# The attention layer of a four-layer graph kernel: rows kept in SBUF and softmax by windows of 64 tiles, instead of five chunks over DRAM

## The chip, the cores and the metric

The kernel runs on one core of a Trainium2 chip. PE is TensorE, DVE is VectorE, ACT is ScalarE, POOL is GpSimd and SP is SyncE, which only issues transfers. The metric is the device time of one execution in microseconds; less is better.

## The reference, cut to what matters

A graph of 6250 nodes with 128 features and 200000 edges, sorted by target node (`dst`), goes through four residual layers. The first three are untouched by the change. The last is a graph attention layer with four heads of 32 features:

```python
h  = relu(layernorm(x))
Wh = einsum('ni,hio->hno', h, W)                       # four heads
e  = leaky_relu(e_l[:, src] + e_r[:, dst], 0.2) + log(clip(edge_weight, 1e-8))
e_max     = segment_max(e.T, dst)                      # per target node and head
alpha     = exp(e.T - e_max[dst])
alpha_sum = segment_sum(alpha, dst)
out = segment_sum(alpha / (alpha_sum[dst] + 1e-8) * Wh[src], dst)
x   = x + out + bias
```

Each edge gathers a row of `Wh` by its source node, is weighted by its softmax weight and is added to its target node. The targets are heavily skewed to low node numbers, so one node's edges can be many.

## The kernel before, in words

The program has one instruction list per engine, written out by hand, with semaphores between them.

**Start and build.** Edges are cut into tiles of 128. GpSimd scatters flags and reads back which block of 128 nodes each tile belongs to, and from this VectorE makes a merged list of steps. In the build (L822 to L835 on ScalarE, L989 to L1002 on PE, L1369 to L1374 on VectorE) each of 4704 steps makes one-hot matrices, clears two columns of a PSUM bank with a tiny matmul (L997), adds a 128 x 300 product into the bank (L1002), and ScalarE copies the bank of the previous pair out (L835). PE and ScalarE load the bank numbers into registers every four steps.

**Three layers** multiply the node features by the adjacency, 49 blocks of 49 float32 matmuls each (L1036). The two linear stages after them work on groups of 7 blocks (L1092, L1102) and make `head_table` in DRAM: per node and head 32 values, a one and the left score.

**Attention.** The edges are laid out so that each of the 128 partitions holds a run of consecutive edges; the runs are cut into five chunks (`CHUNK_ITERS`, 30, 23, 18, 15 and 12 rounds of 16 tiles; 1568 tiles in all).
- `run_gathers` (POOL, L726): one indirect transfer per tile of 128 rows of 544 bytes, into a ring of 16 tiles, in halves of 8.
- `take_rows` (ACT, L901 to L915): waits for a half's rows, stores them to `edge_rows` in DRAM (L912), copies the left scores out, stages the next indices.
- `softmax` (DVE, L1624 to L1699): for a chunk, scans forward and backward over each partition's run, with the ends of the runs turned by PE (L1144, L1148), chained in four partitions and turned back. `exponentials` (ACT, L925) stands in ScalarE's program after the first two rounds of the next chunk's `take_rows`.
- `quad_sums`: for every four tiles SP loads the rows back from DRAM (L636, L638), DVE scales them (L1718), makes a one-hot (L1721), PE adds four products (L1164), DVE adds the result to the node block in SBUF (L1731). There are 636 such steps, in the order of chunks. The chunk's softmax is complete before its sums begin; a node that spans two chunks has its sum rescaled (L1699).
- `quads` (DVE, PE, SP) makes the tables for these steps after the third layer.

The order around the change is set by the order of each engine's list and the semaphores: POOL may gather a chunk ahead while DVE and PE sum the chunk before. Semaphores that bound it: `rows_stored`, `score_taken`, `idx_staged` for POOL, `alphas_ready` and `rows_stored` for SP.

Of the kernel before, what the change touches and what calls it, by code (L numbers as in the profile page):

```python
# [5 lines left out]
P = 128  # L6
N = 6250
E = 200000
D = 128
# [5 lines left out]
RING = 16  # L15
HALF = RING // 2
# [8 lines left out]
SPAN_ITERS = -(-E // (P * RING))  # L25
# [27 lines left out]

CHUNK_ITERS = (30, 23, 18, 15, SPAN_ITERS - 86)
NC = len(CHUNK_ITERS)

SPLIT = 2
SPAN = [RING * i for i in CHUNK_ITERS]
ITER0 = [sum(CHUNK_ITERS[:c]) for c in range(NC + 1)]
RUN0 = [RING * i for i in ITER0]  # L60
EDGE0 = [P * RING * i for i in ITER0]
E_PAD = EDGE0[NC]


QUAD = 4 * P
QUADS = [P * n // QUAD for n in SPAN]
QRING = 6
QBODY = 2 * QRING
QITERS = [-(-(n + BLOCKS - 1) // QBODY) for n in QUADS]
QSTEP0 = [QBODY * sum(QITERS[:c]) for c in range(NC + 1)]  # L70
QCOLS = 2 * P
assert max(QITERS) * QBODY <= QCOLS and all(n % 4 == 0 for n in SPAN)
REC = HEADS3 + 1
# [22 lines left out]
def build(nc, x, src, dst, edge_attr, edge_weight, w, out):  # L96
    ctx = ExitStack()
    with ctx:
# [6 lines left out]
        def dram(name, shape, dt=F32):  # L105
# [10 lines left out]
        right_edges = dram("right_edges", [E_PAD, HEADS3])  # L116
        edge_rows = dram("edge_rows", [E_PAD, ROW3])
        edge_records = dram("edge_records", [E_PAD, REC])
        quad_d = [dram(f"quad_{n}_d", [1, NC * QCOLS], I32) for n in ("block", "tile")]


        X = sb("X", [P, BLOCKS, D])
        H = sb("H", [P, BLOCKS, D])
        H2 = sb("H2", [P, BLOCKS, D])
        arena = sb("arena", [P, 20608])
# [13 lines left out]
        w_all = sb("w_all", [P, len(W_NAMES), D])  # L139
        W = {k: w_all[:, i, :] for i, k in enumerate(W_NAMES)}  # L140
        bias = {k: sb(f"b_{k}", [P, D]) for k in
                ("o", "rel", "self0", "neigh0", "layer0", "self1", "neigh1", "layer1", "agg", "out")}
# [24 lines left out]
        right0 = sb("right0", [P, NC, HEADS3])  # L167
        zeros = sb("zeros", [P, E_PAD // P * HEADS3 // 16])
        dst0 = sb("dst0", [P, NC], I32)
        carry = sb("carry", [P, 6, HEADS3])  # L170
        carry_in = sb("carry_in", [P, 2, HEADS3])
        shift = sb("shift", [P, HEADS3])
        factor = sb("factor", [P, HEADS3])
        chain = sb("chain", [HEADS3, 6, P])
        chain_out = sb("chain_out", [HEADS3, 4, P])
        chain_end = sb("chain_end", [HEADS3, 1])
        block_start = sb("block_start", [P, BLOCKS - 1])
        quad_last_i = sb("quad_last_i", [P, NC], I32)
        quad_last = sb("quad_last", [P, NC])
        quad_count = sb("quad_count", [P, NC])  # L180
        quad_base = sb("quad_base", [P, NC])
        quad_b = sb("quad_b", [P, 2, NC])
        quad_t = sb("quad_t", [P, 2, NC])
        quad_over = sb("quad_over", [P, 2, NC])
        quad_i = sb("quad_i", [P, 2, 2, NC], I32)
        seam_i = sb("seam_i", [P, NC - 1], I32)
        seam = sb("seam", [P, 3, NC - 1])
        seam_b = sb("seam_b", [P, NC - 1], I32)
        seam_place = w_all[:, 0:NC - 1, :]
        assert NC - 1 <= 4  # L190
        quad_rec = sb("quad_rec", [P, QRING, 4 * REC])
        quad_place = sb("quad_place", [P, 4, 4])

        Hflat = H[:, :, :].rearrange("p b f -> p (b f)")
        H2flat = H2[:, :, :].rearrange("p b f -> p (b f)")
        SM = max(SPAN)

# [10 lines left out]
        piece = carve(arena[:, :])  # L208
# [8 lines left out]
        piece = carve(arena[:, :])  # L217
# [6 lines left out]
        piece = carve(arena[:, :])  # L224
# [7 lines left out]
        piece = carve(arena[:, :])  # L232
        HT = piece(BLOCKS * ROW3).rearrange("p (b h f) -> p b h f", h=HEADS3, f=DH3 + 2)
        AGG = piece(BLOCKS * AGG_W).rearrange("p (b f) -> p b f", f=AGG_W)
        run_src = piece(E_PAD // P + RING).bitcast(I32)
        run_dst = piece(E_PAD // P + 2 * NC).bitcast(I32)
        logw = piece(E_PAD // P)
        right_b = piece(SM * HEADS3)
        piece = carve(H2flat)
        rows = piece(RING * ROW3).rearrange("p (r f) -> p r f", f=ROW3)  # L240
        quad_off = piece(NC * QCOLS).rearrange("p (c s) -> p c s", s=QCOLS)
        quad_row = piece(2 * NC * QCOLS).bitcast(I32).rearrange("p (i s) -> p i s", i=2)
        idx_stage = piece(RING).bitcast(I32)
        piece = carve(Hflat)
        record = [piece(SM * REC) for _ in range(2)]
        same_b, keep_b = piece(SM + 1), piece(SM + 1)
        piece = carve(arena[:, 0:BLOCKS * D])
        quad_rows = piece(QRING * 4 * ROW3).rearrange("p (s q f) -> p s q f", s=QRING, q=4)
        quad_onehot = piece(3 * 4 * P).rearrange("p (s q d) -> p s q d", s=3, q=4)
        fwd_b, bwd_b, dst_b = piece(SM), piece(SM), piece(SM + 2)  # L250
# [80 lines left out]
        lin_product = sem("lin_product")  # L331
        lin_used = sem("lin_used")

        idx_staged = sem("idx_staged")
        row_landed = [sem(f"row_landed{j}") for j in range(RING)]
        out_stored = sem("out_stored")
        out_ready = sem("out_ready")
# [86 lines left out]
        def every(a, first, step, n):  # L424

            return bass.AP(tensor=a.tensor, offset=first, ap=[[step, n], [1, 1]])
# [1375 lines left out]
```

## Time and profile before

| | us |
|---|---|
| three timed runs, median (lowest to highest) | 8992.12 (8985.73 to 8995.71) |
| profiled execution, first to last instruction | 9826.5 |
| profiled execution, time around its span | not recorded |
| PE matmul busy | 6633.2 (68%) |
| DVE busy | 4048.7 (41%) |
| ACT busy | 2401.1 (24%) |
| POOL busy | 1659.2 (17%) |

A busy share is an average over stages. The span of the profiled execution is 834 us longer than the median of the timed runs; which stretch that belongs to has to be read from the stages.

### The profile page before, as it was taken

The page shows a single profiled execution, that of the slowest core. Times are in us where ns is not written, and L with a number is a line of the kernel's source. Part 1 is how long each engine was busy: PE and PEld are TensorE (multiplying, and loading weights), DVE is VectorE, ACT ScalarE, POOL GpSimd, SP SyncE. Part 2 cuts the span into 40 slices and gives each one's busy share as a digit, 9 for nine tenths or more (in the row PEclk, how much of TensorE's full clock was granted, in tenths as well). Part 3 has the DMA queues.
Part 4 walks back from the last instruction along what each step waited for, and adds up shares of the span by engine and source line. Part 5 has one row for each costly group of instructions (what it writes and reads, how often), then busy time and mean ns, then how long its engine had stood idle before and what let it go on. Part 6 is the DMA issues. An engine that isn't in the chain of part 4 may idle for free.

```text
span 9826.5 us, 154562 instructions
## 1 busy us (share of the span) xinstructions
PE 6633.2 (68%) x40288; PEld 5093.3 (52%) x40288; DVE 4048.7 (41%) x7654; ACT 2401.1 (24%) x6489; POOL 1659.2 (17%) x1692
## 2 busy tenths in 40 slices
PE   4888888888888888899999999970001152152436
PEld 2444444444444444599999999970001141142335
DVE  6555555555555555422211111120011173182648
ACT  3444444444444444311110000020000000000004
POOL 1000000000000000000000000016667615617250
PEclk9999999999999999999999999985555585585768
DMA  5444444444444444566676667633334464454555
GB/s 185 186 187 186 181 185 189 188 185 184 185 184 184 184 185 184 230 259 262 267 280 276 275 278 279 277 117 94 103 96 139 121 160 116 118 150 139 136 152 161
DMA packets 467828, 1829.40 MB, mean 186 GB/s; under 512 B 163154, under 2 KB 190998, under 8 KB 440556
## 3 DMA queue, kind: packets, MB, share of 16 engines
q1 hardware_dynamic: 383382, 1592.49, 43.5%
q0 software_dynamic: 55728, 121.66, 5.1%
q10 hardware_dynamic: 28224, 109.20, 2.9%
q8 instruction: 246, 4.03, 0.2%
q14 instruction: 248, 2.03, 0.1%
HBM read 972.93 MB, written 850.13 MB: 186 GB/s over the span
## 4 chain that ended last, share of the span: by engine, by line
PE 49%; issue 21%; another core or an unknown queue 9%; ACT 7%; DVE 6%; ACTq 4%; DVEq 1%; SPq 1%; DMA 1%; POOL 0%; POOLq 0%
PE psum L1036 23%; PE psum L1002 22%; ACT arena L835 6%; ACTq L825 2%; DVE arena L1721 2%; PE psum L997 2%; PE psum L1164 1%; DVE arena L1731 1%; ACTq L835 1%; ACTq L822 1%; DVE arena L1718 1%; DVE quad_place L1714 1%; DVEq L1731 0%; PE psum L1102 0%
## 5 line engine op out<-in xcount | busy, mean ns | idle before, releaser
L1002 PE MATMUL psum<-arena 128*128 128x300 f32 x9408 | 3165.0, 468 | 30.3 <-DVE arena L1374 4.7
L835 ACT COPY arena<-psum x4704 | 1921.4, 408 | 2043.9 <-PE psum L1002 1130.2
L1036 PE MATMUL psum<-arena,H 128*128 128x128 f32 x19208 | 2253.1, 277 | 17.8 <-issue 17.8
L1036 PEld LDWEIGHTS psum<-arena,H 128*128 128x128 f32 x19208 | 2230.4, 188 | 18.2 <-issue 18.2
L1164 PE MATMUL psum<-arena 128*128 128x132 f32 x5088 | 849.2, 319 | 1443.1 <-DVE arena L1721 616.8
L1002 PEld LDWEIGHTS psum<-arena 128*128 128x128 f32 x9408 | 1444.8, 194 | 619.5 <-issue 531.2
L726 POOL DMA_INDIRECT H<-head_table,H x1568 | 1540.0, 982 | 1304.3 <-DMA edge_rows<-H 646.5
L1164 PEld LDWEIGHTS psum<-arena 128*128 128x128 f32 x5088 | 725.3, 218 | 1566.4 <-issue 845.3
L1369 DVE TENSOR_TENSOR arena<-iota,arena 128x784 f32<-128x784 f32 x588 | 574.0, 976 | 1630.7 <-PE psum L1002 1628.3
L997 PE MATMUL psum<-zero_b 128*128 128x2 bf16 x4704 | 799.8, 170 | 625.4 <-issue 411.5
L997 PEld LDWEIGHTS psum<-zero_b 128*128 128x128 bf16 x4704 | 463.3, 98 | 1430.4 <-issue 1232.0
L1374 DVE TENSOR_TENSOR arena<-arena 128x784 f32<-128x784 f32 x1176 | 1090.7, 970 | 0.0
L1370 DVE TENSOR_TENSOR arena<-iota,arena 128x1024 f32<-128x1024 f32 x588 | 716.5, 1219 | 0.0
L1731 DVE TENSOR_TENSOR arena<-arena,psum 128x132 f32 x636 | 181.7, 286 | 1165.0 <-remote 943.7
L693 POOL DMA_INDIRECT arena<-tile_rows,step_t_i x37 | 39.5, 1068 | 3656.2 <-PE psum L977 3615.5
L1144 PE MATMUL psum<-ident,carry 128*4 128x128 f32 x30 | 7.2, 410 | 795.5 <-DVEq L1665 795.5
L915 ACT COPY H<-H 128x32 f32 x196 | 48.8, 249 | 2020.9 <-issue 1343.2
L704 POOL DMA_INDIRECT right_edges<-right,first_edge x49 | 51.3, 1048 | 2834.9 <-DVEq L1596 2820.9
L1718 DVE TENSOR_TENSOR arena<-arena,quad_rec 128x528 f32<-128x528 f32 (+1 forms) x636 | 433.2, 681 | 10.4 <-DMA quad_rec<-edge_records 6.9
L1721 DVE TENSOR_TENSOR arena<-iota,quad_place 128x512 f32<-128x512 f32 x636 | 435.3, 684 | 0.0
L872 ACT COPY work<-psum 128x128 f32<-128x128 f32 x196 | 52.3, 267 | 1556.7 <-PE psum L1076 1556.7
L1144 PEld LDWEIGHTS psum<-ident,carry 128*4 128x4 f32 x30 | 3.0, 112 | 798.1 <-DVEq L1665 796.4
(257 smaller groups left out, 2101.4 us busy)
## 6 DMA issues: line engine op xcount, KB each, us to landing
adj<-arena SPq DMA_DIRECT2D x882, 800.0 KB, 4.9
arena<-adj SPq DMA_DIRECT2D x196, 3200.0 KB, 10.0
arena<-edge_rows SPq DMA_DIRECT2D x636, 272.0 KB
edge_rows<-H ACTq DMA_DIRECT2D x196, 544.0 KB
H<-head_table,H POOLq DMA_INDIRECT x1568
arena<-in_edge_attr SPq DMA_DIRECT2D x4, 3072.0 KB, 17.9
quad_rec<-edge_records SPq DMA_DIRECT2D x636, 10.0 KB
head_table<-arena SPq DMA_DIRECT2D x7, 476.0 KB
```

The source lines that it names most:

```text
L726: pool.indirect_dma_start(out=rows[:, j, :], out_offset=None, in_=head_table, in_offset=bass.IndirectOffsetOnAxis(ap=idx_stage[:, j:j + 1] ...
L835: act.copy(evac[half][:, :, bass.ds(place[j % 4], SEG)], banks[:, bass.ds(bank[j % 4], NSEG * SEG)].rearrange("p (w c) -> p w c", w=NSEG)) ...
L997: pe.matmul(banks[:, bass.ds(after[j % 4], 2)], zero_b[:, :], zero_b[:, 0:2], start=True, stop=True, skip_group_check=True)
L1002: pe.matmul(banks[:, bass.ds(cur[j % 4], NSEG * SEG)], place_hot[buf][:, j % BATCH, :], prod[buf][:, j % BATCH, :], start=False, stop=True ...
L1036: mm = pe.matmul(ps_y[slot][:, 0:D], source[:, hi, :], adj_in[slot][:, :, 2 * hi:2 * hi + 2], start=(hi == 0), stop=(hi == NB - 1))
L1164: mm = pe.matmul(ps[j % 3][:, 0:AGG_W], quad_onehot[:, j % 3, q, :], quad_rows[:, j % QRING, q, :].rearrange("p (h f) -> p h f", h=HEADS3) ...
L1369: dve.tensor_tensor(first, counting(HI2), per_step(F_Q, HI2), ALU.is_equal).then_inc(group_hot, 1)
L1370: dve.tensor_tensor(hot, counting(P), per_step(F_LO, P), ALU.is_equal)
L1374: ins = dve.tensor_tensor(pr[:, :, seg * SEG:seg * SEG + HI2], first, per_step(field, HI2), ALU.mult)
L1718: dve.tensor_tensor(rows_, rows_, al, ALU.mult).then_inc(quad_scaled, 1)
L1721: dve.tensor_tensor(quad_onehot[:, j % 3, :, :], iota[:, :].rearrange("p (a d) -> p a d", a=1).to_broadcast([P, 4, P]), place.rearrange("p ...
L1731: dve.tensor_tensor(a, a, ps[j % 3][:, 0:AGG_W], ALU.add)\
```

## The change

The chunks, the DRAM copies of the gathered rows and of the weights, the index staging, the quad steps and their tables are removed. In their place:

- **Windows.** The edges are cut into 25 windows of 64 tiles of 128 consecutive edges (the last has 27 tiles). Windows overlap by one slot: slot 0 of a window holds no edge of its own but the seam, the maximum and the weighted sum so far of the node that the window before ended in, which enters this window's softmax and sums as if it were an edge. The maximum comes by a small matmul of the last partition, the sum by one extra matmul per tile against a 0/1 column (`T_CARRY`).
- **Rows stay in SBUF.** The gathers go into a ring of three windows (192 tiles). POOL waits, per 8 tiles, until the step list has used the tiles of that place.
- **Softmax per window** with a tile per partition (64 partitions), four heads in one scan of 512 elements; the left scores are turned by PE from the gathered rows.
- **Steps.** 1611 steps (1563 tiles and 48 block changes) in one list, as in the build: one clearing matmul, one product of a one-hot and the row into the block's bank, and ScalarE copies a bank out when the block is passed. Tile number, bank numbers and block of each step come from tables.
- **Tables** are built on DVE and PE between the build and the first layer (`tables`), stored by POOL, and a third one (`places`) after layers 1 and 3. POOL loads their inputs before the build, and fills padded copies of `src` and `dst` at the start.

The new lists, cut to what runs in a window:

```python
def gather_rows(k, i, n):                              # POOL
    pool.wait_ge(tab_loaded[i], k * 16 + 16)
    for t in range(n):
        if t % SUB == 0:                               # SUB = 8
            pool.wait_ge(row_added, k * ROWS3 + (i * WIN + min(t + SUB, n)))
        pool.indirect_dma_start(out=rows3[:, ...], in_=head_table, ...)

def turn_window(k, i, n):                              # PE
    pe.wait_ge(rows_landed[i], k * (16 * WIN) + 16 * n)
    for h in range(HEADS3): pe.transpose(ps_el[...], tiles[:, :, h], ident)
    # waits carries_ready: 6 transposes; chains_ready: 2 transposes
    # waits exponents_ready: matmul of the seam maximum; alphas_ready: 4 transposes

def add_rows(k, i, tiles, steps, first=0):             # PE
    for t in range(0, steps, SUB):
        pe.wait_ge(rows_scaled, ...)
        for e in range(t, n):
            pe.matmul(ps_seam[0:1, 0:AGG_W], win_tab[:, i, T_CARRY, e:e + 1], rows[...])
        pe.wait_ge(hot_ready, ...)
        for j in range(t, min(steps, t + SUB)):
            # every 4 steps: three register loads (row, cur, after)
            pe.wait_ge(block_copied, w * WIN + (j - 1 + COPIED3))
            pe.matmul(banks[:, bass.ds(after[j % 4], 2)], zero_b, zero_b[:, 0:2])
            pe.matmul(banks[:, bass.ds(cur[j % 4], AGG_W)], hot3[...], rows3[...]).then_inc(row_added, 1)

def copy_blocks(k, i, first, n):                       # ACT
    for j in range(n):
        # every 4 steps: two register loads (bank, at)
        act.wait_ge(row_added, w * WIN + (j + ADDED3))
        act.wait_ge(block_copied, w * WIN + (j + COPIED3))
        act.copy(AGGX[:, bass.ds(at[j % 4], AGG_W)], banks[:, bass.ds(bank[j % 4], AGG_W)]).then_inc(block_copied, 1)

def steps_of(k, i, tiles, steps):                      # DVE, after softmax(k, i)
    for t in range(0, steps, SUB):
        dve.tensor_tensor(r, r, al, ALU.mult).then_inc(rows_scaled, 1)      # 8 tiles
        dve.wait_ge(row_added, w * WIN + (t + ADDED3 - SUB))
        dve.tensor_tensor(hot3[:, q % HOTS, :, :], iota..., win_tab[:, i, T_PLACE, t:t + SUB]..., ALU.is_equal)
```

The diff in its core, for the parts outside a window:

```diff
-CHUNK_ITERS = (30, 23, 18, 15, SPAN_ITERS - 86)
-QUAD = 4 * P
-QRING = 6
+WIN = 64
+WEDGES = WSLOTS - 1
+WINDOWS = -(-E // WEDGES)
+DEPTH = 3
+STEPS3 = TILES3 + BLOCKS - 1
...
 POOL, start:
+            for a_, t_ in ((src_pad, zero_i), (dst_pad, dst_fill[:, :]), (logw_pad, zeros[:, 0:125])):
+                pool.dma_start(a_[E:PADN]..., t_[...]).then_inc(pads_filled, 16)
+                pool.dma_start(a_[0:2]..., t_[0:1, 0:2]).then_inc(pads_filled, 16)
+            pool.wait_ge(pads_filled, 16 * 6)
+            for a_, s_, o_ in ((src_pad, src, 1), (dst_pad, dst, 2)):
+                pool.dma_start(a_[o_:o_ + E]..., s_...).then_inc(pads_stored, 16)
...
 POOL, before the first step rows:
+            pool.wait_ge(pads_stored, 32)
+            pool.dma_start(logw_t, edge_weight...).then_inc(tabs_loaded, 16)
+            for half in range(HALVES):
+                for a_, t_, o_ in ((src_pad, src_t, 0), (dst_pad, dst_t, 1)):
+                    pool.dma_start(t_[pp, :]..., strided(a_, half * WEDGES + o_, [P, WIN], [HALVES * WEDGES, TCOLS3], [1, P]))
+                pool.dma_start(seam_i[pp, :]..., strided(dst_pad, ..., [0, WIN], [HALVES * WEDGES, TCOLS3], [1, 1]))
+            pool.dma_start(dst0[:, :]..., strided(dst_pad, 1, [P, WIN], [WEDGES, TCOLS3 * HALVES], [1, 1]))
...
 POOL, after the step rows:
+            pool.wait_ge(dst_rows_ready, 1)
+            pool.dma_start(dst_rows..., dst_t...)
+            pool.wait_ge(tab_src_ready, 1)
+            store_tab(T_SRC, turned_t)
+            pool.wait_ge(tab_carry_ready, 1)
+            store_tab(T_CARRY, src_t)
+            pool.wait_ge(steps_ready, 1)
+            pool.dma_start(step_d.rearrange("k (c p) -> p k c", p=P), step_i[:, :, :], allow_slow_non_contiguous=True)
...
 POOL, before the gathers:
-            for c in range(NC):
-                pool.indirect_dma_start(out=right0[:, c, :], ...)
+            for w_ in range(WINDOWS):
+                pool.indirect_dma_start(out=right0[:, w_, :], ...)
...
 ACT, first layer:
+                    if layer == L0 and j == lag:
+                        act.wait_ge(tab_stored, 32)
+                        act.wait_ge(dst_rows_stored, 16)
...
 SP, attention:
+            def reload(k, i, ahead, inputs):
+                w = k * DEPTH + i
+                sp.wait_ge(row_added, w * WIN + (WIN + ADDED3))
+                sp.wait_ge(block_copied, w * WIN + (WIN + COPIED3))
+                load_tab(w + ahead, i)
+                if inputs:
+                    load_edges(w + ahead, i)
+                    load_right(w + ahead, i)
...
 PE and DVE:
-            quads()
+            tables()            # before blocks_of(L0)
+            places()            # after blocks_of(L2B)
```

## Rows read from the trace of the kernel before

**Rows 1.** Busy time by stretch, core 0: stretch, length, PE, PEld, DVE, ACT, POOL, clock, DMA.

```profile
122.00:4110.00 3988.00, 3330.90 (x14298) 1929.97 (x14298) 2347.77 (x3014) 1941.58 (x4779) 37.49 (x35) 0.97 0.46 185
4110.00:4127.00 17.00, 0.00 (x0) 0.00 (x0) 0.00 (x0) 0.00 (x0) 0.00 (x0) 0.61 0.91 364
4127.00:6500.00 2373.00, 2362.34 (x20437) 2357.97 (x20437) 390.75 (x1481) 194.14 (x685) 0.00 (x0) 1.00 0.68 271
...
6661.50:7327.00 665.50, 0.00 (x0) 0.00 (x0) 6.40 (x7) 23.50 (x116) 456.82 (x480) 0.50 0.34 99
...
7856.00:9505.60 1649.60, 576.67 (x3422) 489.39 (x3422) 767.49 (x1888) 39.13 (x186) 718.28 (x720) 0.67 0.50 137
...
9799.00:9826.50 27.50, 0.00 (x0) 0.00 (x0) 17.31 (x18) 0.00 (x0) 0.00 (x0) 0.53 0.41 116
```

**Rows 2.** The gathers' group: durations in ns (min/median/max), and idle before it.

```profile
L726 POOL DMA_INDIRECT H<-head_table,H x1568: 946/952/2769, 6661.5 to 9504.6; - x196
...
  DMA edge_rows<-H: 646.5, 12
```

**Rows 3.** VectorE's add of a quad step (L1731) by stretch, last columns clock, DMA.

```profile
7419.00:7906.50 487.50, 12.01 (x42) 0.51 0.43 125
7906.50:8122.50 216.00, 36.17 (x127) 0.95 0.64 165
9672.70:9799.00 126.30, 27.14 (x96) 0.99 0.76 208
```

**Rows 4.** Timeline of a slow quad step: start, length, engine, line, idle before.

```profile
7488.87 1.48 POOL L726 DMA_INDIRECT H<-head_table,H  x1 [0.30 <-issue]
7489.44 0.69 DVE L1721 TENSOR_TENSOR arena<-iota,quad_place 128x512 f32<-128x512 f32 x1
7490.18 2.13 PE L1164 MATMUL psum<-arena 128*128 128x132 f32 x8 [12.82 <-issue]
7490.66 0.95 POOL L726 DMA_INDIRECT H<-head_table,H  x1 [0.30 <-issue]
7491.91 0.95 POOL L726 DMA_INDIRECT H<-head_table,H  x1 [0.30 <-issue]
...
7508.81 0.29 DVE L1731 TENSOR_TENSOR arena<-arena,psum 128x132 f32 x1 [18.68 <-remote]
```

**Rows 5.** Timeline of the build; last row: a quad step of the last chunk.

```profile
2002.62 0.41 ACT L835 COPY arena<-psum  x1 [0.18 <-PE psum L1002]
2002.93 0.75 PE L1002 MATMUL psum<-arena 128*128 128x300 f32 x2
2003.21 0.41 ACT L835 COPY arena<-psum  x1 [0.18 <-PE psum L1002]
...
9701.94 1.14 PE L1164 MATMUL psum<-arena 128*128 128x132 f32 x8 [0.18 <-DVE arena L1731]
```

**Rows 6.** Groups by line and shape, whole span: busy us, mean ns, idle before.

```profile
L1370 DVE TENSOR_TENSOR arena<-iota,arena 128x1024 f32<-128x1024 f32 x588 | 716.5, 1219 | 0.0
...
L872 ACT COPY work<-psum 128x128 f32<-128x128 f32 x196 | 52.3, 267 | 1556.7 <-PE psum L1076 1556.7
...
L1647 DVE TENSOR_TENSOR_SCAN arena<-H,arena 128x480 f32<-128x480 f32 x4 | 4.6, 1157 | 0.1
...
L1243 DVE CAST arena<-H 128x1664 f32<-128x1664 int32 x1 | 1.9, 1886 | 0.0
```

**Rows 7.** Timeline: first row of the last chunk's softmax, and its exponential.

```profile
9632.07 0.26 DVE L1624 CAST arena<-arena 128x194 f32<-128x194 int32 x1
...
9660.88 0.84 ACT L925 ACTIVATE H<-H 128x768 f32<-128x768 f32 x1 [149.59 <-DVEq L1688]
```

**Rows 8.** GpSimd's timeline: two stores of short runs, the first step rows.

```profile
57.91 1.77 POOL L683 DMA_DIRECT2D bank_rows_d<-H  x1 [11.98 <-DVEq L1300]
59.66 0.54 POOL L684 DMA_DIRECT2D base_d<-base_i  x1
...
111.30 1.04 POOL L693 DMA_INDIRECT arena<-tile_rows,step_t_i  x1 [40.34 <-DMA tile_rows<-arena]
```

## What the change does to the time: a prediction

> **What bounds the kernel now.** I read the stages first [rows 1]. Each row is a stretch with every engine's busy time, the granted clock and the DMA rate. Four stretches matter. The build of the adjacency (122 to 4110 us) and the three matmul layers (4127 to 6500) are not touched by the diff, except at their edges. The attention layer runs from the first gather at 6661.5 to the end: 3165.0 us, a third of the span. In its first 665.5 us GpSimd issues 480 gathers and PE does nothing. Then it gets strange: 720 gathers take 1649.6 us.
>
> The gather's own group [rows 2] says why: GpSimd sat idle 646.5 us, 12 times, until a store of gathered rows had landed. ScalarE issues those stores, and its program puts the exponentials of the last chunk between two rounds of stores, so it waits for the softmax on VectorE, which waits for the sums of the chunk before. Those sums crawl. By the accumulate's group [rows 3], 42 quad steps took 487.5 us while gathers ran (11.6 us each), the next 127 took 216.0 (1.7 each), and the last chunk's 96 took 126.3 (1.3). The timeline [rows 4] shows one slow step: eight matmul records start at 7490.18 and are over 2.13 us later, and VectorE's add, which waits for them, starts at 7508.81 after 18.68 us idle. The gathers go on every 1.26 us all the while.
>
> The page has only the span of the profiled execution, 9826.5 us. The three timed runs have a median of 8992.12, 834 less. So I rebuild the layer without the slow steps: 1568 gathers at the first chunk's pace (665.5 / 480 = 1.387 us) are 2174 us, and the last chunk's softmax, sums and the output (9632.07 [rows 7] to 9826.5) are 194. 6661.5 + 2174 + 194 = 9030, 0.4% from the median. I conclude that the late completions of PE belong to the profiled execution and that the timed layer is bound by the gathers. I work against 9030 and put the difference on 8992.
>
> **The change, part by part.**
> Gathers. Now 1563 (24 windows of 64 and one of 27) instead of 1568, with no store, no index staging and no reload behind them. Back to back they come every 1.256 us [rows 4], so 1963 us if nothing stops them; a window is 80.4.
>
> Rest of a window (softmax, then 64 steps). VectorE does both in order and PE turns the window before it adds, so they don't overlap with the next window's. This is a second pace, and the slower of the two counts.
> A step is a clearing matmul, one 132-column float32 matmul and a ScalarE copy. The build has the same loop with 300 columns. Inside a group of four its steps are 0.61 to 0.62 us apart [rows 5], and 3988.0 / 4704 = 0.848 on the mean, so each group of four pays (0.848 - 0.615) x 4 = 0.93 for two register loads. With 132 columns the copy sets the step: 0.27 (a 128-column copy [rows 6]) + 0.18 idle between copies [rows 5] = 0.45. The new loop has three loads on PE; I take 1.1 per group, between 0.93 and 1.4: 0.45 + 0.275 = 0.725. The extra matmul per tile for the seam is 1.14 / 4 = 0.29 at full clock by the last row of rows 5; I take 0.225, since it runs in eights without a wait. Together 0.95, by 64 is 61 us. Ends: 0.75 (all loads hidden) and 1.2.
> The softmax of a window: four scans of 512 at 1.16 per 480 [rows 6] = 4.9, four short ones 1.9, eight passes over 512 at about 0.7 = 5.6, three round trips over PE at about 1.6, ScalarE's exponential and copy 1.0, the first scaling and one-hot 2.5. That is 21; the first scans start under the last steps of the window before. The last chunk's whole softmax (9632.07 to 9660.88 [rows 7]) is 28.8, with more scans; ends 15 and 29.
> So the rest is 82 us a window, the gathers 80.4. I take 82, ends 75 and 100.
>
> The layer: first window's gathers 80.4 + 24 x 82 = 1968 + last softmax 21 + 75 last steps x 0.95 = 71 + output 27.5 (last row of [rows 1]) = 2168 us.
>
> VectorE against the gathers. The one-hot (L1721) and a gather share something: the gather at 7488.87 took 1.48 instead of 0.95 [rows 4]. There are now 202 one-hots of 1024 columns, 1.22 us each [rows 6]. At 0.53 lost per 0.68 us of one-hot a window's gathers would be 80.4 + 8 x 0.95 = 88, above the 82. But the kernel before has 540 such one-hots that a timed run executes beside gathers; with 0.53 each my rebuilt time would be 9316, 3.6% above the median, where without them it is 0.4% above. So I take nothing and keep 88 for the rivals. The Trainium skill has this as a rule (GPSIMD Engine Reference, Specifications): GpSimd's SBUF interface is shared with VectorE and contends with its instructions that have two SBUF inputs. The trace agrees for this gather; the timed median speaks against it. By the rule the sum is the 88 of rival 3.
>
> The new tables. On GpSimd before the build: seven loads of 64 x 13 or 64 x 26 short runs, 6656 runs. A store of 4 x 37 runs took 1.77 and one of 37 took 0.54 [rows 8], 11 ns per run, so 73 us; GpSimd had 40.34 us free there, so the first step rows come 33 late, and the build with them. The skill says otherwise (DMA: Bandwidth & Descriptors, Anatomy of one DMA): many descriptors can be emitted before the incremental cost shows. By that the term would be 0 to 5. Between build and layer 0: 45 VectorE operations, the ten wide ones about 1.9 each [rows 6], some 25 us, of which the 17 us in which PE had waited for the first adjacency [rows 1] hide most: 10. Then GpSimd stores three tables (1664 + 3328 + 3328 runs, 92 us), and ScalarE waits for them at the third block, 24 us into the layer and 25 after the tables began: 45 late, and PE is 100% busy there, so it isn't made good. 20 more gathers of right0 at 1.3: 26. The old quad tables go: 11 saved between layer 2 and the aggregate (24 us of VectorE, 13 for the new transposes). Sum 103; ends 25 (GpSimd's descriptors free) and 150. Loads of a window (SP) are issued two windows ahead and hidden while a window takes 80 us; without that cover each is some 10 us.
>
> **The sum.** 6661.5 + 103 + 2168 = 8932 against 9030: 98 less, so 8992 - 98 = 8894.
>
> **Rivals.**
> 1. The gathers alone set the pace (chance 0.15). For: the rest has slack if the register loads hide. Then the layer is 1963 + 21 + 71 + 27.5 = 2083 and the time 8809. Against: steps of 0.75 need every load hidden, half of the build's are not.
> 2. PE runs the steps at half clock (0.20), the other side. PE is idle through each softmax, and the granted clock was 0.50 where it idled [rows 1] and 0.51 in the slow steps [rows 3]. The eight records took 2.13 us at the low clock [rows 4] and 1.14 at the high one [rows 5], so both matmuls of a tile are 1.07, and with the clearing 1.2 us: 77 + 21 = 98 a window, layer 80 + 2352 + 21 + 90 + 27.5 = 2571, time 9297. It decides from 86 us a window (98 / 24 = 4 above 82). Against: at 1.3 us a quad step the clock was 0.99 [rows 3].
> 3. VectorE's one-hots hold up GpSimd (0.12): 88 a window, + 8 + 144 = 9046.
> 4. PE's completions are late in timed runs too (0.03), at 11.6 us for each of 1611 steps: above 15,000. Against: 8992 itself.
> 5. The tables cost more than the layer gives (0.03): within 0.2%.
>
> **Chances.** Forecast 0.47, its own range 8780 to 8980. Two thousandths of the time, 18 us, is what a measurement of this kernel can tell from none. From the forecast's 0.47, 0.05 is within that. Faster 0.57, same 0.08, slower 0.35. The range goes from the gathers' pace with cheap tables (8809 - 78 = 8731, less a little for a faster gather unprofiled) to rival 2: 8680 to 9340.
>
> **What would show it.** In the trace after: gathers 1.26 us apart from end to end, with no landing of a store before them (right); windows of 82 us between two exponentials; a step of 0.7 inside a window with ScalarE's copies 0.45 apart; the first step rows at 145 us instead of 111; a gap of some 45 us in layer 0. Wrong: PE's clock at 0.5 in the steps, gathers of 1.5 beside each one-hot, GpSimd idle for the ring. The late PE completions will probably be in the profile again, and make its span useless for the layer.

## The result, and the profile after

The changed kernel takes 8946.34 us (median of 4, 8937.95 to 8955.77) against 8992.85 (median of 4, 8985.73 to 8995.71): ratio 0.9951, 95% interval 0.9936 to 0.9965. That is 46.5 us less; the forecast was 98 less. The time lies in the range, the direction is right, the gain is half. The sum itself, 8932, missed the changed kernel's profiled span, 8939.4, by 7 us. That is luck: its start was 20 us too high (6661.5 for 6641.3), the preparation 53 too high, the layer 80 too low. What failed is the base that the sum was compared with, 9030 for a kernel whose profiled span was 8984.1 when it was profiled again (run 10), and inside it the price of a gather.

The busy time by stretch of the changed kernel, in the same columns as [rows 1] (stretch, length, PE, PEld, DVE, ACT, POOL, clock, DMA). The stretches are: start, build, tables, three layers, linear stages, the row gathers, what follows the last gather.

```profile
0.00:144.90 144.90, 2.10 (x11) 1.56 (x11) 85.47 (x173) 26.09 (x58) 37.25 (x53) 1.00 0.75 205
144.90:4131.50 3986.60, 3333.29 (x14291) 1929.96 (x14291) 2350.17 (x3014) 1940.24 (x4775) 38.26 (x35) 0.98 0.46 185
4131.50:4154.20 22.70, 4.17 (x31) 3.52 (x31) 11.58 (x31) 3.12 (x3) 6.13 (x4) 0.70 0.90 339
4154.20:6532.70 2378.50, 2363.39 (x20433) 2358.95 (x20433) 391.99 (x1481) 195.79 (x686) 12.47 (x13) 0.99 0.69 271
6532.70:6691.40 158.70, 68.14 (x410) 63.69 (x410) 46.14 (x155) 46.71 (x85) 75.98 (x75) 0.66 0.21 34
6691.40:8797.90 2106.50, 1223.85 (x7900) 874.66 (x7900) 770.94 (x1143) 432.83 (x1546) 1630.52 (x1563) 0.75 0.24 56
8797.90:8939.40 141.50, 88.87 (x511) 66.94 (x510) 54.50 (x71) 33.32 (x123) 0.02 (x1) 0.69 0.09 24
```

The gathers of the changed kernel, as [rows 2] has them for before: durations in ns, then what GpSimd's idle time before them ended with, and who waited for them.

```profile
L778 POOL DMA_INDIRECT field<-head_table,cmp x1563: 947/952/2047, 6691.4 to 8797.0; - x196
...
  issue: 456.5, 1498
  PE psum L1263: 19.8, 65
...
  PE psum L1207: 449.5, 24
```

476.3 us of idle time over 1563 gathers is 0.305 each, the gap that stands between any two of them; no gather waits for anything longer than that. GpSimd gathers from 6691.4 to 8797.9 without a break and sets the pace: 2106.5 / 1563 = 1.348 us. But back to back they should take 1.256. 1285 of them do, each under 1 us (median 952 ns); the longest takes 2047.

The rest of a window is not the slower side. One window, same columns: softmax (VectorE's first operation to the first scaling), steps, and the wait for the next window's last gather.

```profile
6947.80:6962.00 14.20, 1.88 (x14) 1.32 (x14) 10.15 (x19) 1.00 (x2) 11.15 (x11) 0.50 0.22 52
6962.00:7020.60 58.60, 49.70 (x320) 35.53 (x320) 22.35 (x30) 17.16 (x64) 45.80 (x43) 0.87 0.22 52
7020.60:7035.00 14.40, 0.99 (x4) 0.54 (x4) 0.00 (x0) 1.28 (x1) 10.81 (x12) 0.53 0.32 77
```

14.2 + 58.6 = 72.8 us of work, then 14.4 in which PE and VectorE wait. Over 24 windows the work is 70 to 75 us and the window 86.3.

Where the slow gathers stand is seen in a timeline of the first steps of that window (start, length, engine, line; GpSimd and VectorE only):

```profile
6961.47 0.95 POOL L778 DMA_INDIRECT field<-head_table,cmp  x1 [0.30 <-issue]
...
6962.12 1.26 DVE L1816 TENSOR_TENSOR field<-field,work 128x1056 f32<-128x1056 f32 x1
...
6962.73 1.49 POOL L778 DMA_INDIRECT field<-head_table,cmp  x1 [0.30 <-issue]
...
6963.30 1.22 DVE L1819 TENSOR_TENSOR params<-iota,cmp 128x1024 f32<-128x1024 f32 x1
...
6964.43 1.25 DVE L1816 TENSOR_TENSOR field<-field,work 128x1056 f32<-128x1056 f32 x1
6964.52 2.00 POOL L778 DMA_INDIRECT field<-head_table,cmp  x1 [0.30 <-issue]
...
6965.60 1.22 DVE L1819 TENSOR_TENSOR params<-iota,cmp 128x1024 f32<-128x1024 f32 x1
...
6966.74 1.25 DVE L1816 TENSOR_TENSOR field<-field,work 128x1056 f32<-128x1056 f32 x1
6966.82 2.00 POOL L778 DMA_INDIRECT field<-head_table,cmp  x1 [0.31 <-issue]
...
6969.12 0.95 POOL L778 DMA_INDIRECT field<-head_table,cmp  x1 [0.30 <-issue]
```

Each slow gather ends 0.83 to 0.84 us after a VectorE instruction does. The scaling that starts at 6964.43 ends at 6965.68; the gather that began at 6964.52 ends at 6966.52, 0.84 later. (Over the whole trace it is 0.82 to 0.84 behind scalings and one-hots, 0.76 to 0.81 behind instructions of the softmax.) A gather alone takes 0.95. So a gather that is held up seems to do its first 0.1 us, to wait for the end of the VectorE instruction that runs, and then to do its other 0.84, untouched by the next VectorE instruction. Summed over the trace, the gathers take 144 us more than 1563 x 0.951: 115 beside scaling and one-hots (0.59 for each of 196 pairs), 29 beside the softmax, most of it at one pair of scans.

### The profile page after: what moved, and what is told of

Read it like the earlier page. It is cut to its first block, busy times and chain, and to the rows that moved or that the text cites. A ratio compares the mean times of both kernels' runs of the same rounds, so it can differ in the third digit from the quotient of the medians.

```text
span 8939.4 us, 161519 instructions
## 1 busy us (share of the span) xinstructions
PE 7083.8 (79%) x43583; PEld 5299.3 (59%) x43583; DVE 3710.8 (42%) x6066; ACT 2678.1 (30%) x7276; POOL 1800.6 (20%) x1742
## 4 chain that ended last, share of the span: by engine, by line
PE 61%; issue 11%; ACT 10%; POOL 6%; ACTq 6%; DVE 4%; DMA 2%; SPq 0%; DVEq 0%; POOLq 0%
PE psum L1074 25%; PE psum L1040 23%; ACT field L888 8%; POOL field L778 5%; PE psum L1263 4%; PE psum L1241 4%; ACTq L878 2%; PE psum L1035 2%; ACTq L875 1%; ACTq L888 1%; ACT field L979 1%; DVE work L1767 1%; DMA field<-head_table,cmp 1%; DVE work L1771 1%; PE psum L1261 1%
## 5 line engine op out<-in xcount | busy, mean ns | idle before, releaser
L1040 PE MATMUL psum<-field 128*128 128x300 f32 x9408 | 3165.8, 468 | 30.2 <-DVE field L1475 4.7
L888 ACT COPY field<-psum x4704 | 1921.6, 408 | 2050.1 <-PE psum L1040 1040.8
L1074 PE MATMUL psum<-field 128*128 128x128 f32 x19208 | 2254.8, 277 | 23.6 <-issue 18.5
L1074 PEld LDWEIGHTS psum<-field 128*128 128x128 f32 x19208 | 2231.9, 189 | 24.0 <-issue 24.0
L1040 PEld LDWEIGHTS psum<-field 128*128 128x128 f32 x9408 | 1446.4, 194 | 612.2 <-issue 519.7
L778 POOL DMA_INDIRECT field<-head_table,cmp x1563 | 1630.5, 1043 | 476.3 <-issue 456.5
L1470 DVE TENSOR_TENSOR field<-iota,field 128x784 f32<-128x784 f32 x588 | 574.0, 976 | 1636.9 <-PE psum L1040 1634.5
L1475 DVE TENSOR_TENSOR field<-field 128x784 f32<-128x784 f32 x1176 | 1090.9, 970 | 0.0
L979 ACT COPY field<-psum x1611 | 432.0, 268 | 1022.5 <-PE psum L1263 701.4
L1263 PE MATMUL psum<-field,params 128*128 x3222 | 734.4, 348 | 1.2 <-issue 0.2
L1471 DVE TENSOR_TENSOR field<-iota,field 128x1024 f32<-128x1024 f32 x588 | 716.5, 1219 | 0.0
L1263 PEld LDWEIGHTS psum<-field,params 128*128 128x128 f32 x3222 | 538.1, 209 | 61.7 <-issue 1.8
L1819 DVE TENSOR_TENSOR params<-iota,cmp 128x1024 f32<-128x1024 f32 x202 | 247.2, 1224 | 662.7 <-PE psum L1263 662.7
```

The costliest lines, as they stand in the source:

```text
L778: pool.indirect_dma_start(out=rows3[:, (i * WIN + t) * ROW3:(i * WIN + t + 1) * ROW3], out_offset=None, in_=head_table, in_offset=bass.Ind ...
L888: act.copy(evac[half][:, :, bass.ds(place[j % 4], SEG)], banks[:, bass.ds(bank[j % 4], NSEG * SEG)].rearrange("p (w c) -> p w c", w=NSEG)) ...
L979: act.copy(AGGX[:, bass.ds(at[j % 4], AGG_W)], banks[:, bass.ds(bank[j % 4], AGG_W)]).then_inc(block_copied, 1)
L1040: pe.matmul(banks[:, bass.ds(cur[j % 4], NSEG * SEG)], place_hot[buf][:, j % BATCH, :], prod[buf][:, j % BATCH, :], start=False, stop=True ...
L1074: mm = pe.matmul(ps_y[slot][:, 0:D], source[:, hi, :], adj_in[slot][:, :, 2 * hi:2 * hi + 2], start=(hi == 0), stop=(hi == NB - 1))
L1263: pe.matmul(banks[:, bass.ds(cur[j % 4], AGG_W)], hot3[:, t // SUB % HOTS, j % SUB, :], rows3[:, bass.ds(row[j % 4], ROW3)].rearrange("p ( ...
```

## The experiments

The theory after the first look (A, a lock): VectorE's instructions with two operands in SBUF keep a gather from starting its work, so they slow the gathers, and these alone set the time. Rivals: B, the two share a path and the loss goes by traffic; C, VectorE has no part in it.

**1 to 3. Take VectorE's instructions away.** `e1_small_hot` shrinks the one-hot, `e2_small_scale` the scaling in the same way, `e3_small_both` both:

```diff
-  dve.tensor_tensor(hot3[:, q % HOTS, :, :], iota[:, :]...to_broadcast([P, SUB, P]), win_tab[...]...to_broadcast([P, SUB, P]), ALU.is_equal)
+  dve.tensor_tensor(hot3[:, q % HOTS, :, 0:1], iota[:, 0:1]...to_broadcast([P, SUB, 1]), win_tab[...], ALU.is_equal)
-  dve.tensor_tensor(r, r, al, ALU.mult)
+  dve.tensor_tensor(r[:, :, :, 0:1], r[:, :, :, 0:1], al[:, :, :, 0:1], ALU.mult)
```

> Leaves out: the one-hot of eight steps (L1819) is computed for one column instead of 128, so its 1.22 us become about 0.2; everything else as in the changed kernel (8946). Theory A, a lock: some 0.7 us after its start a gather needs an interface of SBUF that VectorE holds while an instruction with two SBUF inputs runs; it waits for the end of that one instruction and then gets through. An instruction of length T that falls at random then costs T*T / (2 x 1.256), 0.62 us for the scaling (1.25) alone, as much as the pair costs now (0.59 per group of eight gathers). So the time stays: 8935 to 8955. Theory B, a share: each of the two costs in proportion to its length, half of 196 x 0.59 = 115 us goes: 8888. Theory C, the gathers are slow for another reason (the loads on SP's queue, the DMA engines): 8946, gathers 1.04 us on the mean as now, also in the third run of this set.

> Leaves out: the scaling of eight gathered tiles by the weights (L1816) is done for one column of each head instead of 33; the one-hots stay. Theory A (lock): the one-hot alone (1.22 us) costs 0.59 per group, as the pair does: 8935 to 8955. Theory B (share): half of the 115 us goes, 8888. Theory C: 8946.

> Leaves out both: one-hot and scaling for one column. Theories A and B: the gathers beside the steps take 0.951 us again, a window 64 x 1.256 + 1.2 (what the scans cost) = 81.6 instead of 86.3, 115 us less: 8831. Theory C: 8946. And if the rest of a window (72 us) and not the gathers set the pace, the time falls by more or less than that, with GpSimd waiting for the ring.

Measured: e1 8892.27 (ratio to before 0.9886, 0.9869 to 0.9902), e2 8894.35 (0.9882, 0.9865 to 0.9898), e3 8832.51 (0.9821, 0.9804 to 0.9837). C falls. e3 met its number (114 less, 115 expected): the gathers' mean went from 1.043 to 0.970. But e1 and e2 gave 54 and 52, which is B's number, where A had none. A had taken starts at random moments of a gather, 1.25 squared / (2 x 1.256) = 0.62 us for each. They aren't random: over the trace of e1 a scaling costs 0.32 us on the mean, and a one-hot of e2 0.39. Rows of e1, two scalings, one just ahead of a gather and one just inside:

```profile
6911.87 0.95 POOL L778 DMA_INDIRECT field<-head_table,cmp  x1 [0.30 <-issue]
...
6912.83 1.25 DVE L1816 TENSOR_TENSOR field<-field,work 128x1056 f32<-128x1056 f32 x1
...
6913.13 1.78 POOL L778 DMA_INDIRECT field<-head_table,cmp  x1 [0.30 <-issue]
...
6915.22 0.95 POOL L778 DMA_INDIRECT field<-head_table,cmp  x1 [0.30 <-issue]
...
7005.06 0.97 POOL L778 DMA_INDIRECT field<-head_table,cmp  x1 [0.30 <-issue]
...
7005.18 1.25 DVE L1816 TENSOR_TENSOR field<-field,work 128x1056 f32<-128x1056 f32 x1
...
7006.34 0.95 POOL L778 DMA_INDIRECT field<-head_table,cmp  x1 [0.30 <-issue]
```

The first costs 0.83 us, the second 0.02: the gather of 7005.06 had already begun, and the instruction was over at 7006.43, 0.09 us into the next one. Of e1's 189 scalings the 64 that began 0.1 to 0.2 us into a gather cost 0.03 each, the 17 that began 0.9 to 1.0 into one cost 0.81. The traces of e1 and e2 give a plain rule, and not the 0.7 us after the start that the expectation supposed: an instruction that begins up to 0.3 us after a gather did costs that gather at most 0.02 us (140 cases). One that began 0.05 us or more ahead of the gather and runs on past its first 0.13 us holds it back: the gather ends 0.82 to 0.84 us after the instruction, in all 271 cases. (Of the 13 that began less than 0.05 us ahead, 9 held it back and 4 did not.) In e1, 41 of the 120 times between such groups are 6.3 to 6.4 us, which is five gathers, so a part of the groups fall at the same moment as the last. That e1 and e2 each gave half is thus no sign of a share; what B says of them it says by chance, as the next run shows.

**4. The same work with one operand elsewhere.** `e4_psum` leaves nothing out; the column numbers are copied to unused PSUM columns once, and the weights are read where PE put them.

```diff
+        iota_ps = ps_alpha[:, HEADS3 * WIN:HEADS3 * WIN + P]
+            c.then(dve.tensor_copy(iota_ps, iota[:, :]))
-                        al = alpha[:, :, t:t + n]...
+                        al = ps_alpha[:, 0:HEADS3 * WIN]...[:, :, t:t + n]...
-                    dve.tensor_tensor(hot3[...], iota[:, :]..., win_tab[...]..., ALU.is_equal)
+                    dve.tensor_tensor(hot3[...], iota_ps..., win_tab[...]..., ALU.is_equal)
```

> Nothing left out: the same one-hot and the same scaling, but each with one operand in PSUM (the column numbers copied there once; the turned weights read where PE wrote them). Theory A: an instruction with one SBUF input doesn't hold that interface, so the gain is that of the run without both, 8831, up to 8845 if VectorE is a little slower from PSUM. Theory B: half of the traffic is left, half of the gain, 8888. Theory C: 8946.

Measured: 8831.07 (0.9816, 0.9799 to 0.9832), 115 less than the changed kernel and 163 less than before. A's number, and B's (8888) is out. The profile puts the whole gain in the gather stream, 1991.7 us from the first gather to the last instead of 2106.5. Its groups (busy, mean ns, idle before):

```profile
L779 POOL DMA_INDIRECT field<-head_table,cmp x1563 | 1515.7, 970 | 476.3 <-issue 458.0
L1821 DVE TENSOR_TENSOR params<-psum,cmp 128x1024 f32<-128x1024 f32 x202 | 247.1, 1223 | 673.2 <-PE psum L1264 673.2
```

and a pair beside the gathers:

```profile
6974.79 1.23 DVE L1821 TENSOR_TENSOR params<-psum,cmp 128x1024 f32<-128x1024 f32 x1 [3.44 <-PE psum L1264]
6975.94 1.24 DVE L1818 TENSOR_TENSOR field<-field,psum 128x1056 f32<-128x1056 f32 x1
6976.13 0.95 POOL L779 DMA_INDIRECT field<-head_table,cmp  x1 [0.30 <-issue]
6977.39 0.95 POOL L779 DMA_INDIRECT field<-head_table,cmp  x1 [0.30 <-issue]
```

VectorE is as quick (1223 against 1224 ns), and the gather at 6976.13, 0.19 us after the scaling began and 1.05 before it ended, takes 0.95. The Trainium skill has the rule (SBUF — State Buffer, Who interferes with whom): a VectorE instruction with two SBUF inputs contends with a GpSimd instruction that reads SBUF, one with at most one SBUF input doesn't, and the blocked one waits for the whole instruction. The traces agree: the gathers were held up with two SBUF inputs and not with one, and until the instruction's end. That it is the gather's read and not its write that is blocked, no run here shows. The same section of the Trainium skill infers that generating descriptors is not held up by such instructions; here GpSimd's indirect transfers are, from 0.95 to as much as 2.05 us.

**5 to 7. What timed runs of the kernel before spend.** Two runs end each kernel where the row gathers would begin, one keeps only gathers and stores:

```diff
-            run_gathers(0) ... take_rows, exponentials, softmax(i), quad_sums(i), and their transfers
+            dve.wait_ge(heads_stored, 16 * GROUPS)      # p_before_prefix; p_after_prefix alike
+            for c in range(NC): take_rows(c, 0, CHUNK_ITERS[c])      # p_before_gathers keeps run_gathers and this
```

> Leaves out the attention layer of the kernel before: no gather, no softmax, no sums; it goes from the head products straight to the output, so its time is the start of the layer plus the output's 27. By the profiled execution the first gather starts at 6661.5: 6689. If the waits of 11.7, 3.4 and 11.8 us for PE among the head products belong to the profiled execution only: 6662.

> The same cut in the changed kernel, with all its tables made and loaded. By its profile, first gather at 6691.4: 6719. The difference to the run before is what the preparation costs in timed runs: 30 us if both profiles are true, 57 if the 27 us of late completions were in the profile of before alone. My prediction said 103.

> The kernel before with its gathers, stores of rows and index staging, but without softmax and sums: VectorE and PE do nothing beside them. Theory A (the round trip of stores sets 1.387 us a gather, as in the first chunk of the profile): the run above plus 2174 us, 8836 to 8863, so that little of the timed layer (some 2330 us, 194 of them after the last gather) is due to anything else. Theory B (gathers back to back at 1.256 in timed runs, the rest is lost to softmax and sums): the run above plus 1969, 8631 to 8658.

Measured: 6683.78, 6729.70 and 8652.13 (0.7432, 0.7484, 0.9621; the first is the median of the three executions at 6679 to 6685, without a fourth of 11,220 us). So the preparation costs 46 us in timed runs, between the two values I wrote. And 8652.13 - 6683.78 = 1968 us for 1568 gathers, 1.255 each: with stores of rows behind them as before, no gather is late, and theory A of this run (the round trip of the stores) is out.

**8, 9. VectorE's part in the kernel before.** The one-hot of a quad step from PSUM, and then one-hot and scaling for one column:

```diff
-                                      iota[:, :].rearrange("p (a d) -> p a d", a=1).to_broadcast([P, 4, P]),
+                                      iota_ps.rearrange("p (a d) -> p a d", a=1).to_broadcast([P, 4, P]),      # b_psum_hot
-                    dve.tensor_tensor(rows_, rows_, al, ALU.mult).then_inc(quad_scaled, 1)
+                    dve.tensor_tensor(rows_[:, :, :, 0:1], rows_[:, :, :, 0:1], al[:, :, :, 0:1], ALU.mult).then_inc(quad_scaled, 1)      # b_small_both, with the one-hot shrunk too
```

> The kernel before with the one-hot of a quad step (L1721) reading its column numbers from PSUM; nothing left out. The prediction's argument (timed runs of before don't pay for the one-hots): no change, 8990 to 8999. If timed runs pay 0.18 us for each of 540, as the profile's 250 did (46 us): up to 97 less, 8898; less than that where the gathers wait for stores anyway, or where the scaling in front of it (0.69 us, two SBUF inputs) takes over: some 8950.

> The kernel before; leaves out: the scaling of the gathered rows and the one-hot of a quad step (L1718, L1721) are done for one column of each group. If VectorE's instructions with two SBUF inputs are what slows the gathers of before in timed runs too, the gathers take their 1968 us plus some 22 beside the softmax: 6684 + 1990 + 166 after the last one = 8840, and less if the last 96 quad steps get shorter (down to 8800). If they cost timed runs nothing, as the prediction argued: 8994.

Measured: 8969.99 (0.9974, 0.9964 to 0.9984), 24 less, and 8829.20 (0.9813, 0.9797 to 0.9829), 164 less. "Timed runs pay nothing" is wrong. With one of the two instructions in PSUM the other takes its place as the one the gather waits for, so the first run gives little: in the profile of the kernel before (run 10) 311 gathers end just behind a one-hot and 221 behind a scaling, in that of `b_psum_hot` 477 behind a scaling and none behind a one-hot. The second left out both and came 11 under the 8840 expected.

**10. The kernel before, once more.**

> The kernel before, unchanged, profiled once more. If the late completions of PE (and GpSimd's waits for stores) belong to this kernel's profile, the span is again some 9826. If they belonged to that one execution: a span of some 8991, first row gather at 6649, 1568 gathers without a wait at (8991 - 193 - 6649) / 1568 = 1.371 us, so 1.066 each instead of 0.951, 0.115 x 1568 = 180 us for VectorE's instructions.

Measured: 8985.94, span 8984.1. (In this file each line number is one higher than in the listing.) Its stretches from the end of the build, and its gathers:

```profile
...
4102.80:4120.30 17.50, 0.00 (x0) 0.01 (x1) 0.00 (x0) 0.28 (x1) 0.00 (x0) 0.56 0.87 354
4120.30:6490.80 2370.50, 2360.70 (x20433) 2356.59 (x20433) 390.09 (x1478) 194.22 (x685) 0.00 (x0) 1.00 0.68 271
6490.80:6641.30 150.50, 73.83 (x419) 68.47 (x418) 66.88 (x204) 48.50 (x88) 55.38 (x55) 0.67 0.26 47
6641.30:8791.00 2149.70, 655.40 (x4358) 548.75 (x4358) 989.17 (x2419) 74.61 (x398) 1671.81 (x1568) 0.70 0.59 177
8791.00:8984.10 193.10, 112.99 (x778) 96.65 (x778) 163.63 (x362) 108.43 (x484) 0.00 (x0) 0.83 0.60 166
```

```profile
L727 POOL DMA_INDIRECT H<-head_table,H x1568 | 1671.8, 1066 | 478.2 <-issue 436.4 <-ACT H L902 36.9 <-DMA edge_rows<-H 4.0
```

1.371 us a gather, 1.066 of it the gather, no long wait: the expected numbers to the last digit. But the mean hides two paces. The same stream, first chunk (480 gathers, no VectorE work to speak of) and the rest (columns as in the stretches):

```profile
6641.30:7244.60 603.30, 0.00 (x0) 0.00 (x0) 6.40 (x7) 20.52 (x118) 457.16 (x480) 0.50 0.37 110
7244.90:8791.00 1546.10, 655.40 (x4358) 548.75 (x4358) 982.77 (x2412) 54.09 (x280) 1214.61 (x1088) 0.77 0.67 203
```

The first chunk goes at 603.3 / 480 = 1.257 us a gather, the rate without VectorE, where the profile that the prediction used had 1.387 [rows 1]; the other 1088 gathers, beside softmax and quad steps, take 1.421. So the 1.387 belonged to that one execution too, and it is close to the mean of 1.371 by chance.

Rows of three quad steps show what the late completions of [rows 4] had hidden:

```profile
7559.60 0.69 DVE L1722 TENSOR_TENSOR arena<-iota,quad_place 128x512 f32<-128x512 f32 x1
...
7559.86 1.25 POOL L727 DMA_INDIRECT H<-head_table,H  x1 [0.30 <-ACT H L902]
...
7560.53 0.71 DVE L1719 TENSOR_TENSOR arena<-arena,quad_rec 128x528 f32<-128x528 f32 x1
...
7561.15 0.69 DVE L1722 TENSOR_TENSOR arena<-iota,quad_place 128x512 f32<-128x512 f32 x1
...
7561.41 1.25 POOL L727 DMA_INDIRECT H<-head_table,H  x1 [0.30 <-issue]
...
7562.71 0.69 DVE L1722 TENSOR_TENSOR arena<-iota,quad_place 128x512 f32<-128x512 f32 x1
```

VectorE runs a quad step in 1.56 us without a pause, and so a gather takes 1.56 us with its gap: each gather of these rows waits for the step's one-hot, step after step. 482 of the 1567 spacings between gathers are 1.55 or 1.56 us.

**11 to 13. The smaller terms.** `e5_loads_late` issues the table loads at the fifth step-row gather, `e6_right0` leaves out gathers of `right0` (both on top of the PSUM version), `e7_no_seam` leaves out seam matmuls of the changed kernel:

```diff
+                if c == 4: load_tables()                            # e5: the seven loads of L704 to L713, moved
-            for w_ in range(WINDOWS):                               # e6
+            for w_ in range(5):
-                        for e in range(t, n):                       # e7
+                        for e in ([0] if t == 0 else []) + ([tiles - 1] if n == tiles else []):
```

> The kernel with operands in PSUM (8831), nothing left out; the seven strided loads of the edge tables are issued while the build runs instead of ahead of it. The build began 15.9 us later than before; 5 of them are there before these loads start, so 10 to 11 should come back: 8820. If the loads then hold up the build's own stores or step rows, or the edge attributes were late for another reason: 8831.

> The kernel with operands in PSUM (8831); leaves out 20 of the 25 gathers of right0, filling in a copy instead. They stand in GpSimd's order ahead of the row gathers and take 1.253 us each: 25 less, 8806. If something else set the start of the row gathers: 8831.

> The changed kernel (8946); leaves out all but the first and last seam matmul of a window, some 60 a window. By my prediction (the rest of a window sets the pace) 0.225 us each, 60 x 0.225 x 24 = 324 less: 8620, down to the pace of the gathers at most. If the gathers alone set it, only what follows the last gather gets shorter, the rest of the window before and the last one: 5 to 20 us, 8926 to 8941.

Measured: e5 8832.05 (5 executions, 8825.95 to 8834.32), no gain over 8831.07. Its build does start at 136.1 instead of 145.8, but the build then lasts 3998.6 instead of 3995.3, and the first row gather comes at 6697.2 instead of 6705.2 in profiles whose builds differ by more than that for no reason that I found. e6 8811.98, 19 less where 25 were expected; the trace has the 20 gathers gone (1.25 us each), and the executions of either kernel are spread over 14 to 16 us. e7 8923.57, 23 less against the 324 that the prediction's pace would give: the rest of a window isn't the bound. It is also 2 below the 8926 to 8941 that I expected if the gathers alone set it. The profile has the stream of gathers 23 shorter (mean 1.028 instead of 1.043), the part after the last gather, where I had expected it all, 3 shorter, and a first row gather 14 later. That the shorter groups moved VectorE's starts to cheaper moments fits, but no run shows it alone.

## Why the prediction was wrong, by its own steps

Before is the profile of run 10 here, after the one above; both executions took a time within 7 us of their kernel's median.

| | before | after | change | forecast |
|---|---|---|---|---|
| up to the first row gather | 6641.3 | 6691.4 | +50.1 | +103 |
| row gathers, first to last | 2149.7 | 2106.5 | -43.2 | |
| after the last gather | 193.1 | 141.5 | -51.6 | |
| the layer, both | 2342.8 | 2248.0 | -94.8 | -200 (2368 to 2168) |
| span | 8984.1 | 8939.4 | -44.7 | -98 |

- **The base, 9030.** This step failed. "665.5 / 480 = 1.387" came from the first chunk of a disturbed execution and was read as the price of waiting for stores in every run. Profiled again, the same 480 gathers take 1.257 each; without VectorE all 1568 take 1.255 with their stores (run 7); beside VectorE the mean is 1.371 (run 10). That 1.387 lies near 1.371 is chance, and it made the sum look confirmed. 9030 was 38 us above the median, I let it stand as 0.4%, and put the difference to it on 8992. Against 8992 itself the sum of 8932 would have forecast 60 less, where 46.5 came.
- **"The timed median speaks against it."** The argument against the lock rested on that base: 9030 already held the lock's cost, under the name of a wait for stores. It is in both kernels, some 180 us before (1568 x 0.115) and 144 after. The prediction took nothing in the kernel after: its sum has 80.4 + 24 x 82 = 2048 for the stream of gathers, where 2106.5 was measured, and 120 for what follows, where 141.5 was. The difference of the two costs, 36, is in the 46.5 that the change won. Rival 3 had the mechanism and nearly the size, 88 us a window against 86.3 measured; it got 0.12. But it charged the lock to the changed kernel alone, so its time, 9046, is 100 too high and on the wrong side of before. Its price, 0.95 us for each one-hot, was also read from the wrong instruction: the gather of 7488.87 in [rows 4] ends at 7490.35, 0.83 after the scaling ahead of that one-hot, and the measured cost is 0.59 for a scaling and a one-hot together.

```profile
7488.82 0.70 DVE L1718 TENSOR_TENSOR arena<-arena,quad_rec 128x528 f32<-128x528 f32 x1
```

- **A window is set by its rest, 82 us.** Wrong side: 72 against gathers of 86.3. The softmax took 14.2 (I had 21, its low end was 15), a step 0.92 (0.95). Rival 1, the gathers alone, was right on who sets the pace and wrong on the pace, since it left out what slows them.
- **The preparation, 103.** 50 in the profiles, 46 timed. The strided table loads cost GpSimd 0.82 to 1.03 us each, not some 10. The Trainium skill had it so (DMA: Bandwidth & Descriptors, Anatomy of one DMA: many descriptors can be emitted before the incremental cost shows), and the trace agrees. They cost otherwise:

```profile
field<-in_edge_attr SPq DMA_DIRECT2D x4, 3072.0 KB, 25.0
...
field<-src_pad POOLq DMA_DIRECT2D x2, 416.0 KB, 21.6
```

  These are issues with the median time to landing. The edge attributes land after 25.0 us where the kernel before has 18.0, VectorE waits for them, and the build begins 16.6 late. That the table loads beside them cause it is argued; with these loads moved (e5) the edge attributes land after 18.8 us and the build begins 9.7 earlier, but the whole kernel is no quicker. Then: build 12.1 longer with the same instructions (not explained), tables 5.2, the three layers 8.0 instead of 45 (ScalarE waited 2.4 us for the tables' stores, and PE stood 5.1 us, once), `quads` gone -16, 20 gathers of `right0` +24.3.
- **PE at half clock** (rival 2). The granted clock was 0.50 in the softmax, which is 1.2 GHz, and 0.87 over the steps, in the rows of the window above. It didn't reach 86 us of work.
- **The late completions of PE.** Right: they belonged to one execution. The same kernel profiled again has none. The 27 us of them among the head products also sat in the 6661.5 from which I counted, 20 more than the 6641.3 of run 10. But the conclusion stopped halfway: the waits for stores, the 1.387 with them, belonged to that execution as well.

## What to carry to other kernels

When a stream of indirect gathers on GpSimd sets the pace, look at what VectorE runs beside it: an operand in PSUM instead of SBUF gave 115 us here, 2.5 times what the whole rewrite gave. A profile whose span is far from the timed median is to be taken again before a rate is read from it; a base rebuilt from it can hold the very cost that one then argues away. A mean over stages is to be split before it is called confirmed: the rebuilt 1.387 and the measured 1.371 agreed, while the first chunk runs at 1.257 and the rest at 1.421. And where two streams meet at a lock, the cost depends on where in the other's period each start falls, so leaving out one of two instructions may give half, or nearly nothing.

## What the runs showed of the hardware that I had not expected

- An indirect gather of 128 rows takes 0.951 us plus a gap of 0.304, and is held up by a VectorE instruction with two SBUF inputs that is already running when the gather begins. It then ends 0.83 us after the end of that instruction alone; one that begins up to 0.3 us after the gather costs that gather at most 0.02 us.
- GpSimd can fall into step with VectorE over it: quad steps and gathers of the kernel before both at 1.56 us, for about a third of the gathers.
- The same build, 4704 steps, lasted 3974.5 to 3982 us in the kernel before and its variants and 3986.6 to 3999 in the changed one and its variants. Left open.
